# Halving the head groups of two softmax attentions, with a shorter lead and six PSUM banks for the last score columns, in an eight-stage transformer kernel

## The chip, the cores and the metric

The kernel runs on all 8 cores of one Trainium2 chip. Each core takes one sequence of the batch of eight, and the cores don't talk to each other. The metric is the device time in microseconds (us) of the slowest core. Engines: PE is TensorE, DVE is VectorE, ACT is ScalarE, POOL is GpSimd, SP is SyncE.

## The reference

The input is 8 x 512 x 128. Eight blocks follow each other, each with a residual and a layer norm. Three are attentions with 16 heads of width 8, all over 512 tokens:

```python
# A0 (L0): causal, with a decay; A3 (L3): full, low-rank additions to q and v, then an output projection
scores = einsum('bhid,bhjd->bhij', Q, K) / sqrt(8)      # A0 adds -inf above the diagonal and -(i - j)
out = einsum('bhij,bhjd->bhid', softmax(scores), V)
x = layernorm(x + out @ Wo + bo)
# A2 (L2): full, crossed: keys and values come from given tensors, relu on q, k and v, no projection
q, k, v = relu(x @ Wq + bq), relu(keys @ Wk + bk), relu(values @ Wv + bv)
x = layernorm(x + attention(q, k, v) + x)
```

The others are a mixture of experts (L0), a linear attention, a ternary feed-forward, a second mixture of experts (L2) and a layer of fixed weights that ends the program. The change doesn't touch them.

## The kernel before

Everything is unrolled and the order of each engine is written by hand, with semaphores between them. `attention_stage` (L492) runs three times, as A0 (about 13 to 96 us of the profile), A2 (330 to 412 us) and A3 (458 to 538 us). A2 and A3 are the full attentions.

The 16 heads are four groups (`NG`) of four (`GH`), and the 512 tokens are four tiles (`NT`). A head of a group has its own 32 partitions of a 128-row operand: `Qop[g]` and `Kop[g]`. `Kone[g]` holds each head's keys alone on its 32 partitions, so that a 128-row product gives one head's scores. One row of each block is set aside for minus the row maximum.

There are 64 numbered steps (`HEADS`), 16 for each group, and two products of 128x512 for each:

- `rows(n)` (PE, L727): scores of one head for one tile of queries, into one of three banks `psR`. `maximum(n)` (DVE, L895) reduces them to 128 negated maxima in `negmax`.
- `turn_max(g)` (PE, L741): four small products that turn a group's maxima into rows, in the bank `psT`. `take_max(g)` (DVE, L901) adds them into `Qop[g]`.
- `columns(n)` (PE, L756): the scores of a head transposed, for one tile of keys, with the maximum already subtracted, into one of three banks `psC`. ACT takes the exponential into `PT` (L623).
- `weigh(k)` (PE, L772): unit k = (group, tile of keys). The four heads' values times the exponentials, added in the bank `psO`, once for every four steps. After a group ACT copies `psO` (`copy_out`, L610), PE turns it (`turn_out`, L785) and DVE divides (`scale_out`, L907 and L911).

PE's loop for step n issues `rows(n + LEAD)`, then `columns(n)`, with LEAD = 20; at some steps a turn, a weighing or a turn of outputs comes in between. `columns(0)` needs the maxima of the whole first group, 16 steps. The last 20 steps have no rows any more.

Ahead of the loop the eight operands (keys and queries of four groups) are made in turn: PE projects into a ring of five banks, ACT (and in A0 and A3 PE's `lower`, L700) splits off parts, and in A2 DVE writes the operand (`take_operand`, L855). In A2 `take_operand(n // 2 + 2)` sits ahead of every other maximum of the first twelve. DVE makes `Kone[0]` (A2: four casts at L864), POOL the other groups' (L662). After its own DMA-loaded weights arrive, POOL then splits the next stage's weights. The values (L706) are multiplied into `psR[0]` after the third projection, and `rows(0)` waits until DVE has taken them (L878, in A2 also L884).

## Time and profile before

| | us |
|---|---|
| median of 3 runs (lowest, highest) | 551.93 (550.76, 552.13) |
| the profiled execution, its own time | 555.4 |
| span of its slowest core, core 3 | 553.9 |
| spans of the eight cores | 543.4 to 553.9 |
| busy in the span: PE, DVE, ACT, POOL | 462.3, 296.8, 236.1, 116.5 |
| L895 maxima x192, L623 exponentials x192 | 110.7, 95.6 |
| L727 rows x192, L756 columns x192, L772 weighings x384 | 82.2, 76.6, 46.0 |

A row of the timeline is start, duration, engine, line, operation, output<-inputs, shapes, count, and in brackets how long the engine sat idle before it and what ended that. Matmuls are pipelined and their ends are modelled, so the distance between two starts says what one costs PE, not its duration. PEclk is the granted clock of TensorE as a share of 2.4 GHz.

### The profile page before, as it was taken

What the parts mean: (1) busy time and instruction counts of PE and PEld (TensorE: products, weight loads), DVE (VectorE), ACT (ScalarE), POOL (GpSimd) and SP (SyncE); (2) the same over time, 40 slices, a digit from 0 to 9 for tenths busy, and PEclk for the clock granted to TensorE, in tenths of its full rate; (3) what the DMA queues carried; (4) which work ended last, traced back from release to release, by engine and by line L of the source; (5) the groups of instructions that cost most, each with busy time, mean ns of one, the idle gap of its engine ahead of it and who ended that gap; (6) DMA issues with size and microseconds to landing.
All of it is one profiled execution on the core that took longest, in us unless ns stands there. A gap on an engine that the chain in (4) does not pass through costs nothing. (4 is left out here: it accounts for less than half of the span.)

```text
span 553.9 us, 9294 instructions; the slowest of 8 cores (543.4 to 553.9 us)
## 1 busy us (share of the span) xinstructions
PE 462.3 (83%) x2596; PEld 329.2 (59%) x2596; DVE 296.8 (54%) x742; ACT 236.1 (43%) x455; POOL 116.5 (21%) x136
## 2 busy tenths in 40 slices
PE   1999996699999949999967678899958969899952
PEld 0356654588888837999866553445416954545421
DVE  2255641354445464877435568988322454988314
ACT  0445563132232226555322436266732325466730
POOL 6162000443338012000010143800010014300002
PEclk9989998599999978999996789799975997899995
DMA  5200000413253202000005206000000000000000
GB/s 151 63 2 2 1 0 2 132 41 87 86 128 97 58 20 43 2 1 2 1 1 111 67 1 155 0 1 2 0 0 1 2 0 1 1 1 2 0 1 20
DMA packets 22130, 17.80 MB, mean 32 GB/s; under 512 B 5537, under 2 KB 18480, under 8 KB 22082
## 3 DMA queue, kind: packets, MB, share of 16 engines
q1 hardware_dynamic: 21218, 16.43, 11.5%
q10 hardware_dynamic: 864, 0.79, 0.5%
q8 instruction: 24, 0.39, 0.3%
q14 instruction: 24, 0.20, 0.1%
HBM read 16.94 MB, written 0.26 MB: 31 GB/s over the span
## 5 line engine op out<-in xcount | busy, mean ns | idle before, releaser
L895 DVE TENSOR_REDUCE A_negmax<-A_psR 128x1 fp32r<-128x512 f32 (+3 forms) x192 | 110.7, 618 | 32.3 <-PE A_psR L730 18.8
L623 ACT ACTIVATE A_PT<-A_psC 128x512 f32<-128x512 f32 (+3 forms) x192 | 95.6, 549 | 70.4 <-PE A_psC L756 44.8
L727 PE MATMUL A_psR<-g_Kone,A_Qop 128*128 128x512 f32 (+3 forms) x192 | 82.2, 446 | 7.5 <-DVE A_negmax L895 3.9
L247 POOL TENSOR_TENSOR g_rstd<-g_spread,g_minus_half 128x2 f32<-128x2 f32 (+1 forms) x18 | 13.3, 738 | 332.0 <-DVE g_spread L213 311.9
L756 PE MATMUL A_psC<-A_Qop,g_Kone 128*128 128x512 f32 (+3 forms) x192 | 76.6, 420 | 2.6 <-ACT A_PT L623 2.5
L727 PEld LDWEIGHTS A_psR<-g_Kone,A_Qop 128*128 128x128 f32 x192 | 38.7, 204 | 46.8 <-issue 44.0
L1166 ACT ACTIVATE M_gate<-M_psg,gated_weights_M_b 128x512 f32<-128x512 f32 x36 | 24.8, 690 | 61.6 <-PE M_psg L160 61.6
L1374 DVE SCALAR_TENSOR_TENSOR M_act<-M_psa,gated_weights_M_b,M_gate 128x512 f32<-128x512 f32 x36 | 27.0, 751 | 44.5 <-PE M_psY L1219 31.8
L756 PEld LDWEIGHTS A_psC<-A_Qop,g_Kone 128*128 128x128 f32 x192 | 37.9, 201 | 20.0 <-issue 17.0
L772 PE MATMUL g_psX<-A_PT,A_VA 128*32 128x512 f32 (+3 forms) x384 | 46.0, 550 | 2.6 <-ACT A_PT L623 2.2
L1219 PEld LDWEIGHTS M_psY<-gated_weights_M_W,M_act 128*128 128x128 f32 x288 | 38.7, 198 | 2.9
L1219 PE MATMUL M_psY<-gated_weights_M_W,M_act 128*128 128x128 f32 x288 | 38.8, 281 | 0.0
L256 PE MATMUL g_psX<-g_ident,g_xs 128*128 128x128 f32 x32 | 10.5, 413 | 33.4 <-DVE g_xs L239 24.5
L662 POOL CAST g_Kone<-A_Kop 32x512 fp32r<-32x512 f32 x36 | 23.8, 661 | 35.7 <-ACT A_Kop L587 24.1
L1338 DVE SCALAR_TENSOR_TENSOR g_X<-M_psY,M_w,g_X 128x128 f32<-128x128 f32 x80 | 22.7, 341 | 12.8 <-PE M_psY L1219 12.3
L256 PEld LDWEIGHTS g_psX<-g_ident,g_xs 128*128 128x128 f32 x32 | 5.1, 174 | 37.6 <-issue 36.9
L907 DVE RECIPROCAL A_rden<-g_psX 128x16 f32<-128x16 f32 x12 | 3.0, 252 | 42.2 <-PE g_psX L785 42.2
L1021 POOL TENSOR_TENSOR gated_weights_M_W_low<-gated_weights_M_raw,gated_weights_M_W_high 128x768 fp32r<-128x768 f32 x12 | 22.0, 1834 | 1.7
L1219 PEld LDWEIGHTS M_psY<-experts_weights_M_W,M_act 128*128 128x128 f32 x128 | 17.5, 205 | 1.2
L1721 DVE SCALAR_TENSOR_TENSOR L_Q<-L_ex,L_re 64x512 f32<-64x512 f32 x16 | 11.0, 685 | 13.4 <-ACT L_re L1649 13.1
L1018 POOL CAST gated_weights_M_W_high<-gated_weights_M_raw 128x768 fp32r<-128x768 f32 x12 | 9.9, 825 | 36.7 <-DMA gated_weights_M_raw<-L_ffn_We 36.7
L158 PE MATMUL M_psa<-g_xT_low,gated_weights_M_W_high 128*128 128x512 f32 x36 | 17.6, 489 | 0.0
(375 smaller groups left out, 906.1 us busy)
## 6 DMA issues: line engine op xcount, KB each, us to landing
gated_weights_M_raw<-L_ffn_We SPq DMA_DIRECT2D x12, 384.0 KB, 3.9
gated_weights_M_W<-L_ffn_We SPq DMA_DIRECT2D x12, 192.0 KB, 4.2
A_raw_weights<-L_ffn_w SPq DMA_DIRECT2D x2, 512.0 KB, 7.4
experts_weights_M_W<-L_ffn_w SPq DMA_DIRECT2D x8, 128.0 KB, 6.0
M_raw_weights<-L_attn_Wq SPq DMA_DIRECT2D x1, 512.0 KB, 7.3
M_raw_weights<-L_attn_Wk SPq DMA_DIRECT2D x1, 512.0 KB, 8.2
M_raw_weights<-L_attn_Wv SPq DMA_DIRECT2D x1, 512.0 KB, 3.6
eed_forward_weights_L_Wo<-L_attn_Wo SPq DMA_DIRECT2D x1, 512.0 KB, 5.2
```

What stands on the lines that cost most here:

```text
L158: pe.matmul(out, left[0], right[1], start=start, stop=False, skip_group_check=True)
L623: act.activation(PT[k % 2][:, hh, 0:N], psC[n % BANKS][:, 0:N], ACT.Exp).then_inc(exped, 1)
L662: pool.tensor_copy(Kone[g][block(hh), hh, :], Kop[g][block(hh), :]).then_inc(keys_by_pool, 1)
L727: mm = pe.matmul(out[:, 0:N], Qop[g][:, tokens(u)], Kone[g][:, hh, 0:N], start=True, stop=not causal, skip_group_check=True)
L756: mm = pe.matmul(out[:, 0:N], Kone[g][:, hh, tokens(u)], Qop[g][:, lo:T], start=True, stop=not causal, skip_group_check=True)
L772: mm = pe.matmul(psO[block(hh), lo:T], VA[:, u, GH * g + hh, :], PT[k % 2][:, hh, 0:T - lo], start=(u == 0), stop=(u == NT - 1), tile_posi ...
L895: dve.tensor_reduce(negmax[g % 2][:, u, BLOCK * hh:BLOCK * hh + 1], psR[n % BANKS][:, 0:N], AX.X, ALU.max, negate=True).then_inc(maxed, 1)
L1021: pool.tensor_tensor(low, raw, high.bitcast(F32), ALU.subtract).then_inc(self.cut_low, 1)
L1166: act.activation(gate[n % 2][:], psg[n % 2][:], ACT.Gelu, bias=bias)\
L1219: mm = pe.matmul(psY[x % 2][:, t, :], act_[n % RING][:, t * P:(t + 1) * P], weights.second(x)[:, c, :], start=(c == 0 and t == 0), stop=(c ...
L1338: return dve.scalar_tensor_tensor(out=acc[:, t, :], in0=psY[x % 2][:, t, :], scalar=w[:, t, e:e + 1], in1=acc[:, t, :], op0=ALU.mult, op1= ...
L1374: dve.scalar_tensor_tensor(out=act_[n % RING][:], in0=psa[n % 2][:], scalar=bias, in1=gate[n % 2][:], op0=ALU.add, op1=ALU.mult)\
```

## The change

In the full attentions (`halved`) a group's 16 steps come in two halves: first heads 0 and 1 for the four key tiles, then heads 2 and 3 (`place`). Each half is a batch of 8 with its own turn of the maxima, eight turns in place of four. The sum of queries and maxima goes into one of two new tiles `Qmax`, as the second half still needs `Qop` without them. LEAD is 14, and `columns(0)` follows 12 rows; until the lead is reached two rows go with each column. `PT` has four tiles in place of two, and the weighings of a group are at steps 11, 14, 18 and 21 counted from its first (in the last group 11, 13 and after the loop). The values are multiplied after the last projection, into `psO`, and DVE takes them after maximum 14. In A2 the operands of groups 1 to 3 are taken at maxima 2, 5, 20, 24, 36 and 40, two of the four key casts at maxima 4 and 6, and `high` and `whole` have four tiles. `rows(0)` no longer waits for the values.

In all three attentions the last columns (from step 54, in A0 from 48) go through six banks: `psC` and the `psR` that the rows have left. A0 is otherwise as it was. The diff, cut to its core:

```diff
@@ -495,21 +495,30 @@
     NB = 2 * NG
     BANKS = 3
     HEADS, UNITS = NG * NT * GH, NG * NT
-    LEAD = NT * GH + GH
     with ExitStack() as ctx:
         m = Stage(nc, ctx, tag)
         causal, crossed = wts.causal, wts.crossed
+        halved = not causal
+        BATCH = NT * GH // 2 if halved else NT * GH
+        batches = [BATCH * (b + 1) for b in range(HEADS // BATCH)]
+        LEAD = BATCH + (6 if halved else GH)
         xs, xT = G.xs, G.whole
         Qop, Kop = ([m.sb(f"{n}op{g}", [P, T], F32R) for g in range(NG)] for n in "QK")
         Kone = G.Kone
         if later:
             later.place(m)
-        high = [m.sb(f"high{i}", [P, T], F32R) for i in range(2)]
-        whole = [m.sb(f"whole{i}", [P, T]) for i in range(2)]
+        TAKEN = 4 if crossed else 2
+        high = [m.sb(f"high{i}", [P, T], F32R) for i in range(TAKEN)]
+        if crossed:
+            whole = [m.sb(f"whole{i}", [P, T]) for i in range(TAKEN)]
         VA = m.sb("VA", [P, NT, H, BLOCK])
-        PT = [m.sb(f"PT{i}", [P, GH, T]) for i in range(2)]
+        PTS = 4 if halved else 2
+        PT = [m.sb(f"PT{i}", [P, GH, T]) for i in range(PTS)]
         negmax = [m.sb(f"negmax{i}", [P, NT, P], F32R) for i in range(2)]
+        if halved:
+            Qmax = [m.sb(f"Qmax{i}", [P, T], F32R) for i in range(2)]
         Osb, O = m.sb("Osb", [P, T]), m.sb("O", [P, NT, P])
         if not crossed:
...
+        valued = psO if halved else psR[0]
...
+        def place(n):
+            g, i = divmod(n, NT * GH)
+            if halved:
+                half, i = divmod(i, BATCH)
+                return g, i // 2, 2 * half + i % 2
+            return g, i // GH, i % GH
+        def queries(n):
+            return Qmax[n // BATCH % 2] if halved else Qop[n // BATCH]
+        LAST = 54 if halved else 48
+        def column_bank(n):
+            return (psC + psR)[(n - LAST) % (2 * BANKS)] if n >= LAST else psC[n % BANKS]
+        def column_bank_free(n):
+            return n - BANKS + 1 if n < LAST + BANKS else n - 2 * BANKS + 1 if n >= LAST + 2 * BANKS else 0
+        assert LAST % BANKS == 0
+        OPERANDS = (2, 5, 20, 24, 36, 40)
+        WEIGH = {NT * GH * g + n: NT * g + u for g in range(NG)
+                 for u, n in enumerate((11, 14, 18, 21) if g < NG - 1 else (11, 13))}
+        FIRST = BATCH + 4
...
                 for n in range(HEADS):
-                    k, hh = divmod(n, GH)
-                    u = k % NT
-                    if u == 1 and hh == 0 and k >= NT:
-                        copy_out(k // NT - 1)
+                    g, u, hh = place(n)
+                    k = g * NT + u
+                    if g and n % (NT * GH) == (6 if halved else GH):
+                        copy_out(g - 1)
                     N = T - u * P if causal else T
-                    if hh == 0 and k >= 2:
-                        act.wait_ge(weighed, k - 1)
+                    if hh == 0 and k >= PTS:
+                        act.wait_ge(weighed, k - PTS + 1)
                     act.wait_ge(columns_made, n + 1)
-                    act.activation(PT[k % 2][:, hh, 0:N], psC[n % BANKS][:, 0:N], ACT.Exp).then_inc(exped, 1)
+                    act.activation(PT[k % PTS][:, hh, 0:N], column_bank(n)[:, 0:N], ACT.Exp).then_inc(exped, 1)
...
                 def values():
                     src = wts.vT if crossed else xT
+                    if halved:
+                        pe.wait_ge(whole_ready if crossed else op_ready, 4)
                     for t in range(NT):
-                        mm = pe.matmul(psR[0][:, tokens(t)], src[:, tokens(t)], wts.Wv[:], start=True, stop=True)
+                        mm = pe.matmul(valued[:, tokens(t)], src[:, tokens(t)], wts.Wv[:], start=True, stop=True)
...
+                    if crossed and n == 1:
+                        pe.wait_ge(keys_by_vector, 2)
+                    if crossed and n == BATCH:
+                        pe.wait_ge(keys_by_vector, GH)
+                    if n % (NT * GH) == 0:
                         pe.wait_ge(op_ready, 2 * (g + 1))
                         if g:
                             pe.wait_ge(keys_by_pool, GH * g)
                         else:
                             pe.wait_ge(keys_by_vector, 1)
-                    if n == 0:
+                    if n == 0 and not halved:
                         pe.wait_ge(v_ready, 1)
...
-                def turn_max(g):
-                    pe.wait_ge(maxed, NT * GH * (g + 1))
-                    if g > 1:
-                        pe.wait_ge(out_scaled, g - 1)
+                def turn_max(b):
+                    pe.wait_ge(maxed, batches[b])
+                    group = b // 2 if halved else b
+                    if group > 1 and (b % 2 == 0 or not halved):
+                        pe.wait_ge(out_scaled, group - 1)
+                    elif b:
+                        pe.wait_ge(max_in, b)
+                    elif halved:
+                        pe.wait_ge(whole_ready if crossed else op_ready, len(RING))
                     for t in range(NT):
-                        mm = pe.matmul(psT[:, tokens(t)], negmax[g % 2][:, t, :], G.ident_r[:], start=True, stop=True)
+                        mm = pe.matmul(psT[:, tokens(t)], negmax[b % 2][:, t, :], G.ident_r[:], start=True, stop=True)
...
                 def columns(n):
-                    k, hh = divmod(n, GH)
-                    g, u = divmod(k, NT)
+                    g, u, hh = place(n)
                     lo = u * P if causal else 0
                     N = T - lo
-                    if u == 0 and hh == 0:
-                        pe.wait_ge(max_in, g + 1)
-                    if n >= BANKS:
-                        pe.wait_ge(exped, n - BANKS + 1)
-                    out = psC[n % BANKS]
-                    mm = pe.matmul(out[:, 0:N], Kone[g][:, hh, tokens(u)], Qop[g][:, lo:T],
+                    if n % BATCH == 0:
+                        pe.wait_ge(max_in, n // BATCH + 1)
+                    if n < BANKS:
+                        if halved:
+                            pe.wait_ge(whole_ready if crossed else op_ready, len(RING) + n + 1)
+                    elif column_bank_free(n):
+                        pe.wait_ge(exped, column_bank_free(n))
+                    out = column_bank(n)
+                    mm = pe.matmul(out[:, 0:N], Kone[g][:, hh, tokens(u)], queries(n)[:, lo:T],
...
+                    if k == 0 and halved:
+                        pe.wait_ge(v_ready, 1 + crossed)
+                    pe.wait_ge(exped, NT * GH * g + BATCH + 2 * (u + 1) if halved else GH * (k + 1))
...
+                    if halved and n == NB:
+                        turn_max(0)
+                    if n == (NB if halved else 2):
                         values()
                     if n > 2:
-                        for _ in range(min(3 if causal else 2, NT * GH - done)):
+                        for _ in range(min(3 if causal else 2, (FIRST if halved else NT * GH) - done)):
                             rows(done)
                             done += 1
-                pe.wait_ge(op_ready, NB)
-                for n in range(done, LEAD):
-                    rows(n)
-                    if n == NT * GH:
-                        turn_max(0)
+                if not halved:
+                    pe.wait_ge(op_ready, NB)
+                    for n in range(done, LEAD):
+                        rows(n)
+                        if n == NT * GH:
+                            turn_max(0)
+                    done = LEAD
                 for n in range(HEADS):
-                    k, hh = divmod(n, GH)
-                    g, u = divmod(k, NT)
-                    if n + LEAD < HEADS:
-                        rows(n + LEAD)
-                    if (n + LEAD) % (NT * GH) == 2 and g + 1 < NG:
-                        turn_max(g + 1)
+                    g, u, hh = place(n)
+                    target = min(n + LEAD + 1, FIRST + 2 * n if halved else HEADS)
+                    for i in range(done, min(target, HEADS)):
+                        rows(i)
+                        if i - 2 in batches[(0 if not halved else 1):-1] and i > LEAD:
+                            turn_max(batches.index(i - 2))
+                    done = max(done, target)
+                    if n + LEAD == HEADS + 2:
+                        turn_max(len(batches) - 1)
                     columns(n)
-                    if hh == 2 and k:
-                        weigh(k - 1)
-                    if u == 1 and hh == 3 and g:
+                    if halved and n in WEIGH:
+                        weigh(WEIGH[n])
+                    if not halved and hh == 2 and n > GH:
+                        weigh(g * NT + u - 1)
+                    if g and n % (NT * GH) == (9 if halved else 7):
                         turn_out(g - 1)
+                if halved:
+                    weigh(UNITS - 2)
...
+                def take_key(hh):
+                    dve.tensor_copy(Kone[0][block(hh), hh, :], Kop[0][block(hh), :]).then_inc(keys_by_vector, 1)
                 if crossed:
                     take_operand(0)
                     dve.wait_ge(op_ready, 1)
-                    for hh in range(GH):
-                        last = dve.tensor_copy(Kone[0][block(hh), hh, :], Kop[0][block(hh), :])
-                    last.then_inc(keys_by_vector, 1)
+                    take_key(0)
+                    take_key(1)
                     take_operand(1)
...
+                def take_values():
+                    dve.wait_ge(v_made, 1)
+                    dve.wait_ge(filled, 1)
+                    heads = lambda v: v.rearrange("p t (h d) -> p t h d", d=HD)
+                    bias = wts.bv[:].rearrange("p (h d) -> p h d", d=HD).unsqueeze(1).broadcast_to([P, NT, H, HD])
+                    made = dve.tensor_tensor(VA[:, :, :, 0:HD], valued[:].rearrange("p (t h d) -> p t h d", t=NT, d=HD),
+                                             bias, ALU.add)
+                    made.then_inc(v_ready, 1)
...
-                def take_max(g):
-                    dve.wait_ge(max_turned, g + 1)
-                    dve.tensor_tensor(Qop[g][:], psT[:], Qop[g][:].bitcast(F32), ALU.add).then_inc(max_in, 1)
+                def take_max(b):
+                    g = BATCH * b // (NT * GH)
+                    dve.wait_ge(max_turned, b + 1)
+                    if halved and b >= 2:
+                        dve.wait_ge(columns_made, BATCH * (b - 1))
+                    dve.tensor_tensor(queries(BATCH * b)[:], psT[:], Qop[g][:].bitcast(F32), ALU.add).then_inc(max_in, 1)
...
+                if not halved:
+                    take_values()
+                dve.wait_ge(filled, 1)
                 for n in range(HEADS + NT * GH):
                     g, i = divmod(n, NT * GH)
-                    if crossed and n % 2 == 0 and n // 2 + 2 < NB:
-                        take_operand(n // 2 + 2)
+                    if crossed and n in OPERANDS:
+                        take_operand(OPERANDS.index(n) + 2)
+                    if crossed and n in (4, 6):
+                        take_key(n // 2)
                     if n < HEADS:
                         maximum(n)
-                    if i == (g > 1) and g:
+                    if halved:
+                        if n == batches[0]:
+                            take_max(0)
+                        if n == 14:
+                            take_values()
+                        if n - 1 in batches[1:]:
+                            take_max(batches.index(n - 1))
+                    elif i == (g > 1) and g:
                         take_max(g - 1)
-                    if i == 12 and g >= 2:
+                    if i == (6 if halved else 12) and g >= 2:
                         scale_out(g - 2)
```

## Rows read from the trace of the kernel before

**Rows 1.** Stretches of both full attentions, slowest core: busy time and count per engine, clock.

```profile
core 3: us, PE busy (x) PEld busy (x) DVE busy (x) ACT busy (x) POOL busy (x), PEclk, DMA share, GB/s
...
356.00:391.90 35.90, 35.72 (x186) 19.31 (x184) 30.31 (x51) 24.35 (x47) 2.63 (x2) 0.98 0.01 1
...
474.90:480.40 5.50, 3.58 (x13) 1.97 (x13) 5.21 (x9) 0.00 (x0) 1.49 (x3) 1.00 0.00 1
480.40:484.10 3.70, 3.70 (x10) 2.76 (x9) 3.30 (x6) 2.23 (x4) 0.00 (x0) 0.54 0.00 0
```

**Rows 2.** Timeline of PE in A3, two units and one with a turn of maxima.

```profile
485.13 1.06 PE L772 MATMUL g_psX<-A_PT,A_VA 128*32 128x512 f32 x8
...
486.69 0.39 PE L727 MATMUL A_psR<-g_Kone,A_Qop 128*128 128x512 f32 x1
...
487.15 0.39 PE L727 MATMUL A_psR<-g_Kone,A_Qop 128*128 128x512 f32 x1
...
488.20 1.06 PE L772 MATMUL g_psX<-A_PT,A_VA 128*32 128x512 f32 x8
...
491.72 1.07 PE L772 MATMUL g_psX<-A_PT,A_VA 128*32 128x512 f32 x8
```

**Rows 3.** Timeline of PE, the last columns and weighings of A2.

```profile
399.94 0.60 PE L785 MATMUL g_psX<-g_ident,A_Osb 128*128 128x128 f32 x4
400.30 1.11 PE L756 MATMUL A_psC<-A_Qop,g_Kone 128*128 128x512 f32 x3
401.34 1.06 PE L772 MATMUL g_psX<-A_PT,A_VA 128*32 128x512 f32 x8
...
404.08 1.07 PE L772 MATMUL g_psX<-A_PT,A_VA 128*32 128x512 f32 x8
...
406.41 1.07 PE L772 MATMUL g_psX<-A_PT,A_VA 128*32 128x512 f32 x8 [0.84 <-ACT A_PT L623]
```

**Rows 4.** Timeline of PE, the last weighing of A3.

```profile
531.75 1.06 PE L772 MATMUL g_psX<-A_PT,A_VA 128*32 128x512 f32 x8 [0.84 <-ACT A_PT L623]
```

**Rows 5.** Timeline of all engines, the start of A2.

```profile
335.50 1.71 DVE L864 CAST g_Kone<-A_Kop 32x512 fp32r<-32x512 f32 x4
...
337.92 0.68 DVE L878 TENSOR_TENSOR A_VA<-A_psR,middle_weights_cross_bv 128x512 f32<-128x512 f32 x1
...
338.75 0.70 PE L727 MATMUL A_psR<-g_Kone,A_Qop 128*128 128x512 f32 x2 [1.81 <-DVE A_VA L878]
...
339.05 0.75 DVE L855 SCALAR_TENSOR_TENSOR A_Kop<-A_high,e_weights_cross_low_mask,A_whole 128x512 fp32r<-128x512 f32 x1
...
339.71 1.28 DVE L895 TENSOR_REDUCE A_negmax<-A_psR 128x1 fp32r<-128x512 f32 x2
```

**Rows 6.** Timeline of all engines, the start of A3.

```profile
463.99 1.05 PE L706 MATMUL A_psR<-late_weights_lora_Wv,g_xT_whole 128*128 128x128 f32 x8
...
466.06 0.71 PE L727 MATMUL A_psR<-g_Kone,A_Qop 128*128 128x512 f32 x2
...
472.35 0.63 PE L727 MATMUL A_psR<-g_Kone,A_Qop 128*128 128x512 f32 x2
...
472.85 5.50 DVE L895 TENSOR_REDUCE A_negmax<-A_psR 128x1 fp32r<-128x512 f32 x9 [0.26 <-PE A_psR L727]
...
477.89 0.64 PE L741 MATMUL g_psX<-g_ident_r,A_negmax 128*128 128x128 f32 x4 [0.73 <-DVE A_negmax L895]
...
478.64 0.69 DVE L901 TENSOR_TENSOR A_Qop<-g_psX,A_Qop 128x512 fp32r<-128x512 f32 x1 [0.29 <-PE g_psX L741]
...
480.38 0.46 PE L756 MATMUL A_psC<-A_Qop,g_Kone 128*128 128x512 f32 x1
```

**Rows 7.** Timeline of PE, the last weighing of A0.

```profile
88.29 0.43 PE L772 MATMUL g_psX<-A_PT,A_VA 128*32 128x128 f32 x8 [0.52 <-ACT A_PT L623]
```

**Rows 8.** Timeline of DVE, the last maxima and the last turn of A2.

```profile
389.75 2.09 DVE L895 TENSOR_REDUCE A_negmax<-A_psR 128x1 fp32r<-128x512 f32 x3
392.83 0.69 DVE L901 TENSOR_TENSOR A_Qop<-g_psX,A_Qop 128x512 fp32r<-128x512 f32 x1 [0.99 <-PE g_psX L741]
```

More of the change, by code:

```diff
@@ L558, in take_whole @@
                     act.wait_ge(projected, n + 1)
-                    if n >= 2:
-                        act.wait_ge(op_ready, n - 1)
-                    act.activation(whole[n % 2][:], bank(n)[:], ACT.Relu, bias=sides[s][1][:, g:g + 1])\
+                    if n >= TAKEN:
+                        act.wait_ge(op_ready, n - TAKEN + 1)
+                    act.activation(whole[n % TAKEN][:], bank(n)[:], ACT.Relu, bias=sides[s][1][:, g:g + 1])\
                        .then_inc(whole_ready, 1)
                     act.wait_ge(whole_ready, n + 1)
-                    act.activation(high[n % 2][:], whole[n % 2][:], ACT.Copy).then_inc(high_ready, 1)
+                    act.activation(high[n % TAKEN][:], whole[n % TAKEN][:], ACT.Copy).then_inc(high_ready, 1)
                 def take_high(n):
@@ new lines, in _ @@
+                for n in range(HEADS):
+                    g, u, hh = place(n)
+                    target = min(n + LEAD + 1, FIRST + 2 * n if halved else HEADS)
[6 more added lines that the diff above has]
+                        turn_max(len(batches) - 1)
+                    columns(n)
+                    if halved and n in WEIGH:
[3 more added lines that the diff above has]
+                    if g and n % (NT * GH) == (9 if halved else 7):
@@ L854, in take_operand @@
                     dve.wait_ge(high_ready, n + 1)
-                    dve.scalar_tensor_tensor(out=sides[s][2][g][:], in0=high[n % 2][:].bitcast(F32),
-                                             scalar=wts.low_mask[:, sides[s][3]:sides[s][3] + 1], in1=whole[n % 2][:],
+                    dve.scalar_tensor_tensor(out=sides[s][2][g][:], in0=high[n % TAKEN][:].bitcast(F32),
+                                             scalar=wts.low_mask[:, sides[s][3]:sides[s][3] + 1],
+                                             in1=whole[n % TAKEN][:],
                                              op0=ALU.mult, op1=ALU.add).then_inc(op_ready, 1)
+                def take_key(hh):
+                    dve.tensor_copy(Kone[0][block(hh), hh, :], Kop[0][block(hh), :]).then_inc(keys_by_vector, 1)
                 if crossed:
@@ L872, in _ @@
                     last.then_inc(keys_by_vector, 1)
-                dve.wait_ge(v_made, 1)
-                dve.wait_ge(filled, 1)
-                heads = lambda v: v.rearrange("p t (h d) -> p t h d", d=HD)
-                bias = wts.bv[:].rearrange("p (h d) -> p h d", d=HD).unsqueeze(1).broadcast_to([P, NT, H, HD])
-                made = dve.tensor_tensor(VA[:, :, :, 0:HD], psR[0][:].rearrange("p (t h d) -> p t h d", t=NT, d=HD),
-                                         bias, ALU.add)
-                made.then_inc(v_ready, 1)
@@ L886, in maximum @@
                 def maximum(n):
-                    k, hh = divmod(n, GH)
-                    g, u = divmod(k, NT)
+                    g, u, hh = place(n)
                     N = (u + 1) * P if causal else T
+                    b = n // BATCH
                     dve.wait_ge(rows_made, n + 1)
-                    if u == 0 and hh == 0 and g >= 2:
-                        dve.wait_ge(max_turned, g - 1)
-                    dve.tensor_reduce(negmax[g % 2][:, u, BLOCK * hh:BLOCK * hh + 1], psR[n % BANKS][:, 0:N], AX.X,
+                    if n % BATCH == 0 and b >= 2:
+                        dve.wait_ge(max_turned, b - 1)
@@ L896, in maximum @@
+                    dve.tensor_reduce(negmax[b % 2][:, u, BLOCK * hh:BLOCK * hh + 1], psR[n % BANKS][:, 0:N], AX.X,
                                       ALU.max, negate=True).then_inc(maxed, 1)
-                def take_max(g):
-                    dve.wait_ge(max_turned, g + 1)
-                    dve.tensor_tensor(Qop[g][:], psT[:], Qop[g][:].bitcast(F32), ALU.add).then_inc(max_in, 1)
+                def take_max(b):
[4 more added lines that the diff above has]
+                    dve.tensor_tensor(queries(BATCH * b)[:], psT[:], Qop[g][:].bitcast(F32), ALU.add).then_inc(max_in, 1)
```

15 lines of the change are left out of this document (5 added, 10 removed).

## Prediction

> **What bounds the kernel now.** I read the clocks and spans of the cores, then the busy time of the stretches of A2 and A3, then the timeline of each engine in them. In the loop of A2 PE is busy 35.72 of 35.90 us and DVE 30.31 [rows 1]: while rows and columns go together, PE sets the pace. A rows and a columns matmul together cost PE 0.46 us (486.69 to 487.15), and a unit of four steps with its weighing 3.07 (485.13 to 488.20), so a weighing costs 3.07 - 4 x 0.46 = 1.23 us. A unit with a turn of maxima takes 3.52, so a turn costs 0.45 [rows 2]. A turn of outputs costs 0.36 to the next columns, and I take 0.43 with the switch back. Once the rows have ended a unit takes 2.74 us (401.34 to 404.08), where PE has only 4 x 0.23 + 1.23 = 2.15 to do: columns wait for exponentials that free three banks, exponentials for PE to leave a weighing. The last weighing starts at 406.41, after 0.84 us of idleness [rows 3]; in A3 at 531.75 [rows 4]. I use these two starts as the finish line, for the copy, turn, division and norm behind them don't change.
>
> So a shorter path must come from PE's idle time: ahead of `columns(0)`, and in the tail. The change takes no rows, columns, weighing or exponential away.
>
> **A2, up to columns(0).** DVE casts four keys in 1.71 us from 335.50, then takes the operand, then the values (337.92 to 339.05, 1.13), and PE's first rows, at 338.75, had waited for the values [rows 5]. Two casts fewer bring the second operand to 335.50 + 0.86 = 336.36, done 0.75 later, so `rows(0)` starts near 337.25. The first maximum follows about 0.5 later, as 472.35 to 472.85 in A3 [rows 6], at 337.8. A maximum costs 5.50 / 9 = 0.61 [rows 6], an operand 0.66 (339.05 to 339.71) [rows 5]. Eight maxima, two operands and two casts are 4.9 + 1.3 + 0.9 = 7.1: the first batch is done at 344.9. PE then has a turn (0.45), the values (1.05 [rows 6]) and two rows (0.46), and `columns(0)` starts at 347.0. DVE in this time takes maximum 8, waits for the turn (0.75 from its start, 477.89 to 478.64 [rows 6]), adds the maxima (0.69), and starts maximum 10 at about 347.1.
>
> **A2, steps 0 to 10.** Nothing but rows, columns and one turn are on PE here, 24 x 0.23 + 0.45 = 6.0 us. DVE has more: `rows(24)`, ahead of `columns(10)`, waits for maximum 21, so twelve maxima (7.3), the values (1.13), one take of maxima (0.69) and one operand (0.66), 9.8 us. DVE sets this phase: `columns(10)` at 347.1 + 9.8 + 0.3 = 357.2.
>
> **A2, from there to the last weighing.** PE has 39 pairs (17.9), 14 columns alone (3.2) and the rest of columns(10) (0.2), fifteen weighings (18.5), six turns of maxima (2.7) and three of outputs (1.3): 43.8 us. DVE needs 0.61 for a pair where PE needs 0.46, but only in the five or six steps without a weighing (22 to 26 and so on), and it enters them with three empty banks `psR`, worth 3 x 0.61. The two operands, the takes and the division that fall there are covered by the weighing at each end. So I cost the alternation at nothing; were the cover gone, it would be 3 x 0.7 us for each stage. In the tail `weigh(12)` at step 59 waits for four exponentials behind a copy of the outputs: I add 1.0. The six banks let PE run ahead, so that the 0.59 a unit of the old tail is gone. The last weighing starts at 357.2 + 44.8 = 402.0, before it was 406.41: **-4.4 us**. Four more turns (4 x 0.45 = 1.8) are in it.
>
> **A3.** Here `rows(0)` waited for the values too, which took PE 1.05 us in the midst of the projections (463.99), and starts at 466.06 [rows 6]. Without them I put rows about 0.5 earlier. The ninth and tenth rows then are at 472.35 - 0.5 = 471.85; 0.47 for them, a wait for ACT until 472.7 and a `lower` to 473.2; turn, values and two rows 1.95: `columns(0)` at 475.2, against 480.38 [rows 6]. DVE starts maximum 10 at 475.35; twelve maxima, values (0.69) and a take are 8.7: `columns(10)` at 484.4. With 43.8 + 1.0 the last weighing is at 529.2, against 531.75 [rows 4]: **-2.5 us**. Of 5.2 us won at the start, half goes to DVE's phase and to the turns, since PE's own work from `columns(0)` on is longer by eight rows, 1.8 of turns and the values.
>
> **A0.** Only the banks of the last columns change. PE's last weighing waits 0.52 us for ACT, which starts nothing new behind it [rows 7]. The gain is at least nothing and at most that wait and as much again at the columns ahead; I take **-0.5**.
>
> **The rest.** The longer `PT`, `Qmax` and `high` cost no instruction. POOL's casts of the later groups' keys follow operands taken later, and its split of the next stage's weights follows these; POOL is busy 2.63 us of the loop's 35.90 [rows 1], so both are covered. Without that cover the next stage would start late by at most these splits. ACT's operands of groups 2 and 3 wait in four tiles and not on its queue. No DMA is added or moved.
>
> **Sum.** 4.4 + 2.5 + 0.5 = 7.4 us off the profiled execution's 555.4, so 548.0. The median of the runs is 551.93, 3.5 lower, so I put the same difference there: **544.5 us**.
>
> **Rivals.**
> *DVE waits at each turn.* DVE is in order, and at a turn it has nothing but to wait for PE: 0.99 us at the last turn of A2 [rows 8], and PE waited 0.73 for it at the first of A3 [rows 6]. If DVE stood 0.99 at each of the seven turns behind `columns(0)`, it would be the bound. A2: 347.1 + 54 x 0.61 + 1.13 + 4 x 0.66 + 7 x 0.69 + 7 x 0.99 = 395.6 for maximum 63, then 9.6 of PE's work (a turn, 12 columns, four weighings, a turn of outputs, the 1.0 wait): 405.2. A3: 475.35 + 32.9 + 0.7 + 4.8 + 6.9 + 9.6 = 530.3. That is -1.2, -1.5 and -0.5, 548.7 us in all. It decides from about 0.5 us of wait a turn. For it: the turn sits behind two more maxima only. Against: in mid-loop the turn came without a DVE gap of note, as PE's 3.52 us unit shows [rows 2].
>
> *The clock falls (the other side).* Ahead of the low stretch of A3 PE was busy 3.58 of 5.50 us; then the clock was granted at 0.54, near the lower level of 1.2 GHz, for 3.70 us [rows 1]. In steps 0 to 10 PE now has 6.0 us of work in 9.3 to 10.2, a share like that before the fall. If the clock falls at step 10, the weighings come in the low stretch. Each microsecond of it costs half of one where PE sets the pace. At 10 us in each stage it costs 10 in all: 554.5 us, slower; it cancels the gain from 7.4 us a stage. The one stretch shown here is half of that, and costs 3.7, for 548.2.
> The Trainium skill (TensorE: Matmul & The Clock Gate, section "A second HAM failure mode: psum-queue depth-cycling") says that a PE which idles briefly and often between groups of matmuls, because it cycles through PSUM banks, makes the clock swing between its two levels. By that rule the three banks `psR` under a shorter lead would bring this rival about; by the loop's granted clock of 0.98 [rows 1], where both rings have three banks, they wouldn't.
>
> *The first phase isn't held by DVE.* If PE alone counted from `columns(0)`, 49.6 + 1.0 us of work end at 397.6 in A2 and 525.8 in A3: -8.8, -6.0, -0.5, 536.6 us. DVE's 9.8 us of instructions speak against it.
>
> *The change doesn't do what it says:* losses at bank switches and the new `weigh` order eat the whole 7.4, 551.9 us. It needs 0.11 us at each of 64 steps of A2; PE's wait for exponentials is near nothing in the loop, so little speaks for it.
>
> **How the numbers follow.** Forecast 0.58 (its own range 541.5 to 547.5, by the 2.1 a stage that the alternation may lose and about as much that PE's phases may give back); DVE at the turns 0.13; the clock 0.15, a third of it each faster, within and slower; the first phase free 0.06; nothing gained 0.08. The range takes in the forecast, DVE at the turns and the short fall of the clock, and reaches toward the free first phase: 540.0 to 550.0. A measurement of this kernel can't tell 0.3% (1.7 us, so 550.3 to 553.6) from no change. Faster by over 0.3% is 0.58 + 0.13 + 0.06 + 0.05 = 0.82, within it 0.08 + 0.05 = 0.13, slower 0.05.
>
> **What would show it.** In the profile after: `columns(0)` of A2 some 9 us ahead of its old place and of A3 5; DVE without a gap up to maximum 21; then PE without one, groups of 16 steps at 13.6 us; a tail without waits on ACT but one; eight turns a stage. Gaps of DVE behind each L741 would be the first rival, a granted clock near a half after the first columns the second. If PE's groups take over 14.5 us, my covered alternation was wrong.

## The result and the profile after

The changed kernel took 543.21 us, the median of 4 runs (541.44 to 544.73), beside 551.52 of the kernel before: ratio 0.9849 [0.9814, 0.9884], 8.3 us faster. In its profiled execution, of 542.66 us, the eight spans go from 534.9 to 541.1 us; before they went from 543.4 to 553.9. A few runs below had cores whose clock in the loop of A2 was granted at 0.81; they are left out of the segments.

The page of the changed kernel, busy time of each engine:

```profile
PE 457.1 (84%) x2628; PEld 325.6 (60%) x2628; DVE 303.4 (56%) x750; ACT 236.7 (44%) x455; POOL 115.4 (21%) x136
```

The lines have moved: rows L773, maxima L970, turn of maxima L794, taking them L980, columns L812, weighing L831, turn of outputs L844, values L749 and L953, VectorE's key cast L933, POOL's L702. A segment runs from one start to another in the timelines, "(10)" is `columns(10)`, "wl" the start of a stage's last weighing.

| segment, us | before | after | forecast |
|---|---|---|---|
| A0: columns(0) to wl | 47.5 to 50.0 | 47.26, 48.83 on one core | -0.5 |
| A2: first projection to rows(0) | 7.75 | 6.41 | -1.5 |
| A2: rows(0) to columns(0) | 17.26 | 11.77 (10.87 on core 3) | 9.75 |
| A2: columns(0) to (10) | 6.7 to 6.8 | 10.1 | 10.2 |
| A2: columns(10) to wl | 43.7 | 45.3 | 44.8 |
| A2: columns(0) to wl | 50.50 | 55.40 | 55.0 |
| A3: first projection to rows(0) | 7.71 mean | 7.33 (7.56 on core 3) | -0.5 |
| A3: rows(0) to columns(0) | 14.3 to 15.0 | 9.31 | 9.7 |
| A3: columns(0) to wl | 50.5 to 51.4 (6.7 to 7.5, then 43.85) | 54.15 (9.33 + 44.83) | 54.0 (9.2 + 44.8) |
| A0's wl to A2's first projection | 238.2 to 242.7 | 238.9 to 240.8 | unchanged |
| A2's wl to A3's first projection | 48.2 to 51.9 | 46.95 to 50.8 | unchanged |

Stretches of the changed kernel, core 0 (start:end, length, busy time and count per engine, granted clock, DMA), which answer to [rows 1]: the start of A2, then both stages before and behind `columns(10)`. The last two rows are of core 3, for the same work as the first two.

```profile
332.00:336.00 4.00, 2.51 (x7) 0.80 (x5) 3.87 (x7) 2.74 (x5) 1.46 (x3) 1.00 0.01 2
336.00:340.00 4.00, 3.62 (x17) 3.07 (x17) 3.04 (x6) 0.27 (x1) 0.00 (x0) 0.73 0.00 0
340.00:344.00 4.00, 3.37 (x10) 1.65 (x8) 3.89 (x8) 2.20 (x4) 0.00 (x0) 0.85 0.00 0
...
339.61:349.80 10.19, 8.14 (x29) 4.80 (x27) 10.08 (x18) 5.36 (x10) 1.35 (x3) 0.92 0.00 0
349.80:395.00 45.20, 44.19 (x252) 22.06 (x251) 32.80 (x57) 30.89 (x58) 11.51 (x12) 1.00 0.01 1
458.60:467.90 9.30, 7.75 (x28) 4.33 (x27) 9.07 (x16) 5.25 (x10) 1.15 (x2) 1.00 0.00 1
467.90:512.80 44.90, 44.04 (x254) 22.04 (x254) 31.04 (x54) 30.88 (x58) 0.00 (x0) 1.00 0.01 1
...
333.69:337.69 4.00, 2.51 (x7) 0.82 (x5) 3.87 (x7) 2.74 (x5) 1.47 (x3) 1.00 0.02 6
337.69:341.69 4.00, 3.50 (x20) 2.51 (x19) 3.60 (x7) 0.87 (x2) 0.00 (x0) 1.00 0.00 0
```

Up to `columns(10)` DVE is busy 10.08 of 10.19 us and PE 8.14: DVE's phase. Behind it PE is busy 44.19 of 45.20 at a clock of 1.00: PE's phase. From `rows(0)` on only the start of A2 shows a lower clock, 0.73, behind a stretch in which PE was busy 2.51 of 4.00 us. That stretch alone doesn't bring it: core 3 was busy the same 2.51 of 4.00, and its clock stayed at 1.00.

Timeline of that start on core 0, changed kernel, beside [rows 5]; in brackets the idle time and its releaser:

```profile
331.62 2.10 POOL L702 CAST g_Kone<-A_Kop 32x512 fp32r<-32x512 f32 x3 [0.43 <-POOL g_Kone L702]
331.68 0.83 DVE L933 CAST g_Kone<-A_Kop 32x512 fp32r<-32x512 f32 x1
...
333.26 1.00 DVE L926 SCALAR_TENSOR_TENSOR A_Qop<-A_high,e_weights_cross_low_mask,A_whole 128x512 fp32r<-128x512 f32 x1
...
334.89 0.42 DVE L933 CAST g_Kone<-A_Kop 32x512 fp32r<-32x512 f32 x1
...
335.57 1.08 PE L773 MATMUL A_psR<-g_Kone,A_Qop 128*128 128x512 f32 x2 [0.86 <-DVE g_Kone L933]
...
336.89 0.63 PE L794 MATMUL g_psX<-g_ident_r,A_negmax 128*128 128x128 f32 x4 [0.24 <-DVE A_negmax L970]
...
337.36 1.59 PE L749 MATMUL g_psX<-middle_weights_cross_Wv,middle_weights_cross_vT 128*128 128x128 f32 x8
...
339.61 0.63 PE L812 MATMUL A_psC<-A_Qmax,g_Kone 128*128 128x512 f32 x1
```

The third key cast takes 0.83 us while POOL casts and the fourth 0.42 without it; the operand between them takes 1.00 instead of 0.75. The values take 1.59 us at the lower clock, and 1.05 at the full one [rows 6].

PE at the end of A2 and A3, core 0, changed kernel, beside [rows 3, 4]:

```profile
390.53 1.06 PE L831 MATMUL g_psX<-A_PT,A_VA 128*32 128x512 f32 x8 [0.76 <-ACT A_PT L663]
...
393.83 2.23 PE L831 MATMUL g_psX<-A_PT,A_VA 128*32 128x512 f32 x16
...
511.59 2.23 PE L831 MATMUL g_psX<-A_PT,A_VA 128*32 128x512 f32 x16
```

The last two weighings now go back to back; the wait for ACT has moved to 390.53. From `columns(51)` to the last weighing it is 9.76 us, before and after.

### The profile page after: what moved, and what is told of

It reads as the page before. It is cut to its first block and busy times, and to the rows that moved or that the text cites. A ratio compares the mean times of both kernels' runs of the same rounds, so it can differ in the third digit from the quotient of the medians.

```text
span 541.1 us, 9419 instructions; the slowest of 8 cores (534.9 to 541.1 us)
## 1 busy us (share of the span) xinstructions
PE 457.1 (84%) x2628; PEld 325.6 (60%) x2628; DVE 303.4 (56%) x750; ACT 236.7 (44%) x455; POOL 115.4 (21%) x136
## 5 line engine op out<-in xcount | busy, mean ns | idle before, releaser
L970 DVE TENSOR_REDUCE A_negmax<-A_psR 128x1 fp32r<-128x512 f32 (+3 forms) x192 | 110.4, 618 | 26.7 <-PE A_psR L776 17.6
L663 ACT ACTIVATE A_PT<-A_psC 128x512 f32<-128x512 f32 (+3 forms) x177 | 89.2, 548 | 61.6 <-PE A_psC L812 38.7
L773 PE MATMUL A_psR<-g_Kone,A_Qop 128*128 128x512 f32 (+3 forms) x192 | 79.9, 433 | 7.1 <-DVE A_negmax L970 4.7
L773 PEld LDWEIGHTS A_psR<-g_Kone,A_Qop 128*128 128x128 f32 x192 | 37.4, 196 | 46.1 <-issue 44.2
L831 PE MATMUL g_psX<-A_PT,A_VA 128*32 128x512 f32 (+3 forms) x384 | 46.0, 551 | 2.8 <-ACT A_PT L663 2.0
L812 PE MATMUL A_psC<-A_Qmax,g_Kone 128*128 128x512 f32 x120 | 48.0, 412 | 0.0
L1310 PEld LDWEIGHTS M_psY<-gated_weights_M_W,M_act 128*128 128x128 f32 x288 | 37.2, 191 | 2.9
L1310 PE MATMUL M_psY<-gated_weights_M_W,M_act 128*128 128x128 f32 x288 | 37.4, 274 | 0.0
L702 POOL CAST g_Kone<-A_Kop 32x512 fp32r<-32x512 f32 x36 | 22.4, 623 | 60.5 <-DVE A_Kop L926 32.2
L812 PEld LDWEIGHTS A_psC<-A_Qmax,g_Kone 128*128 128x128 f32 x120 | 22.4, 191 | 9.4 <-issue 7.3
L812 PE MATMUL A_psC<-A_Qop,g_Kone 128*128 128x512 f32 (+3 forms) x57 | 22.5, 407 | 0.0
L1812 DVE SCALAR_TENSOR_TENSOR L_Q<-L_ex,L_re 64x512 f32<-64x512 f32 x16 | 11.0, 686 | 14.6 <-ACT L_re L1740 14.3
L831 PEld LDWEIGHTS g_psX<-A_PT,A_VA 128*32 128x32 f32 x384 | 7.8, 107 | 16.4 <-issue 15.6
```

Of the source, the lines that this page charges most:

```text
L663: act.activation(PT[k % PTS][:, hh, 0:N], column_bank(n)[:, 0:N], ACT.Exp).then_inc(exped, 1)
L702: pool.tensor_copy(Kone[g][block(hh), hh, :], Kop[g][block(hh), :]).then_inc(keys_by_pool, 1)
L773: mm = pe.matmul(out[:, 0:N], Qop[g][:, tokens(u)], Kone[g][:, hh, 0:N], start=True, stop=not causal, skip_group_check=True)
L812: mm = pe.matmul(out[:, 0:N], Kone[g][:, hh, tokens(u)], queries(n)[:, lo:T], start=True, stop=not causal, skip_group_check=True)
L831: mm = pe.matmul(psO[block(hh), lo:T], VA[:, u, GH * g + hh, :], PT[k % PTS][:, hh, 0:T - lo], start=(u == 0), stop=(u == NT - 1), tile_po ...
L970: dve.tensor_reduce(negmax[b % 2][:, u, BLOCK * hh:BLOCK * hh + 1], psR[n % BANKS][:, 0:N], AX.X, ALU.max, negate=True).then_inc(maxed, 1)
```

## The experiments

Segments are measured as above. Kernels of one series share its runs of the kernel before.

**Both kernels again.** On another chip, 5 rounds; no edit.

> The changed kernel once more. From the first rows to the last weighing the stages repeat: first columns to last weighing 55.4 us in A2 and 54.15 in A3 on every core. The time outside the attentions is the question. If it depends on where TensorE's low clock falls (theory), the blocks between A0's last weighing and A2's first projection take 238.9 to 243 us and the one between A2's last weighing and A3's first projection 47.0 to 52 us, differently on different cores, as in the kernel before. If the change itself shortened them (rival), they stay near 238.9 and 47.0 on most cores, and the ratio is again 0.985.

> The kernel before once more. Theory (the low clock falls anywhere): the block between A2 and A3 again takes values spread over 48.2 to 51.9 us, some cores near the 47.0 of the changed kernel. Rival (the change shortened it): no core under 48.2. The attention stages repeat to 0.1 us where the clock is the same: 17.26 and 50.5 us in A2, 14.3 and 50.5 or 51.4 in A3.

Measured: 544.35 us against 553.72, ratio 0.983 [0.980, 0.986]. The segments of A2 and A3 came out as in the table. The blocks whose code the change leaves alone did not: A2's wl to A3's first projection took 47.0 to 50.8 us (mean 49.1) in the changed kernel and 48.2 to 51.4 (49.3) before; A0's wl to A2's first projection 238.4 to 242.1 (239.4) and 239.3 to 242.5 (240.5). The theory put down for the kernel before failed: its cores were to come near 47.0 behind A2, and none of the eight came under 48.2, as the rival had it. But in the changed kernel only three of eight cores were near 47.0, not most, and the ratio was no worse for a mean of 49.1 in that block. So the gain in the stages is firm, and what the change does to the blocks behind it is not settled.

**Six banks alone.** The kernel before, with the columns of steps 48 and on, and so their exponentials, in six banks in all three attentions:

```
+LAST = 48
...
-                    out = psC[n % BANKS]
+                    out = column_bank(n)
```

> The kernel before, with nothing changed but the six banks for the columns from step 48, in all three attentions. Theory as predicted: each unit of the last sixteen columns in A2 and A3 goes from 2.74 to about 2.2 us, so first columns to last weighing 50.5 less 1.5 to 2.5 us in each, and A0 less 0.3: 3.5 to 5 us in all. Rival (PE only meets the exponentials later): under 0.7 us for a stage, since the last weighing waits for the last exponential anyway.

Measured: 551.53 against 553.72 us, ratio 0.9958 [0.9929, 0.9988]. Columns(0) to wl: A0 -0.33, A2 50.50 to 49.94, A3 to 50.65 (from `columns(10)` on, where the clock is the same, 43.85 to 43.27). PE at the end of A2 in this kernel, core 6:

```profile
402.80 1.06 PE L780 MATMUL g_psX<-A_PT,A_VA 128*32 128x512 f32 x8
403.79 0.50 PE L764 MATMUL A_psR<-A_Qop,g_Kone 128*128 128x512 f32 x1
405.13 1.06 PE L780 MATMUL g_psX<-A_PT,A_VA 128*32 128x512 f32 x8 [0.84 <-ACT A_PT L631]
```

The last weighing waits 0.84 us for ACT as in [rows 3]: with more banks PE meets the exponentials later, not less. The rival holds: under 0.7 us a stage.

**The change without the banks.** `LAST = 54 if halved else 48` becomes `LAST = 66`.

> The changed kernel with three banks to the end in all three attentions. If the six banks gave what the prediction's tail assumed, first columns to last weighing grow by 1 to 2 us in A2 and A3 (55.4 and 54.15 before the edit) and by 0.3 in A0 (47.26). If not, by under 0.5 us, because PE has four weighings to do among the last twelve columns and is the bound itself.

Measured: A0 +0.32, A2 55.48, A3 54.17. In A2 the changed kernel has 55.50 on the core whose clock stayed at 1.00, as two cores' did here, so both differences are nothing. In the halved stages the banks give nothing; in A0 they give 0.3.

**POOL's casts later.** In A2 POOL waits for VectorE's four keys:

```
+    if crossed:
+        pool.wait_ge(keys_by_vector, GH)
     for g in range(1, NG):
```

> The changed kernel, but in A2 GpSimd starts its casts of the keys only when VectorE has done its four. Theory (in the changed kernel VectorE's third key cast takes 0.83 us and the operand behind it 1.00, against 0.42 and 0.75 elsewhere, because GpSimd casts at the same time): these go back to 0.42 and 0.75, and first rows to first columns in A2 falls from 11.77 by about 0.7 us. Rival (PE's queue sets that time: projections and the wait for keys): it stays within 0.2 us. A3 stays at 9.31 and 54.15.

Measured: rows(0) to columns(0) 10.19 to 10.28 us (cores 0, 1, 4, 5) where 10.86 was the best before; the start of maximum 0 to the end of maximum 7 took 7.48 instead of 8.14. Timeline of core 4:

```profile
334.21 0.42 DVE L935 CAST g_Kone<-A_Kop 32x512 fp32r<-32x512 f32 x1
...
335.38 0.75 DVE L928 SCALAR_TENSOR_TENSOR A_Qop<-A_high,e_weights_cross_low_mask,A_whole 128x512 fp32r<-128x512 f32 x1
...
337.39 2.82 POOL L704 CAST g_Kone<-A_Kop 32x512 fp32r<-32x512 f32 x4 [11.81 <-DVE g_Kone L935]
```

Cast and operand are back at 0.42 and 0.75: 0.41 + 0.25 = 0.66, the whole gain against cores at the same clock. Columns(0) to wl stayed 55.5. But the block behind A2 took 49.4 to 50.9 us on these cores (50.8 in the changed kernel on core 3, which has the 10.87), so the end of the kernel hardly came sooner.

**Operands later.** `OPERANDS`, (2, 5, 20, 24, 36, 40), becomes (2, 5, 22, 25, 36, 40), so that no operand lies between `columns(0)` and `columns(10)`.

> The changed kernel, with the operands of group 2 in A2 taken at maxima 22 and 25 in place of 20 and 24. Theory (VectorE sets the pace of steps 0 to 10, PE that of the rest): columns(0) to columns(10) falls by the one operand that leaves this phase, 0.66 us, and first columns to last weighing from 55.4 to about 54.8. Rival (PE's queue or the exponentials set that phase too): no change over 0.15 us. If the casts by GpSimd come too late for rows(32), it grows.

Measured: columns(0) to (10) 9.53 instead of 10.19 us, but to columns(11) 10.79 as before, and 55.47 to the end. DVE's 0.66 is given back one step later.

**Values later.** `values()` behind `columns(2)`, taken at maximum 18.

> The changed kernel, with the values multiplied behind columns(2) in both full attentions, not ahead of rows(10), and taken at maximum 18. First rows to first columns falls by what the values cost PE there, 1.05 to 1.25 us, in A2 (11.77) and A3 (9.31). Theory (VectorE sets steps 0 to 10): of that only VectorE's own wait for rows(10) is won, so first rows to last weighing falls by about 0.5 us in each. Rival (PE sets them): the whole 1.05 to 1.25.

Measured: A2 rows(0) to columns(0) 10.7 us, then 57.6 to 57.8 to wl: +2.2; A3 9.12 and 54.45. Stretches and timeline of core 1, changed as above:

```profile
338.00:342.00 4.00, 3.55 (x9) 2.25 (x8) 3.92 (x7) 1.20 (x2) 0.00 (x0) 0.51 0.00 0
342.00:346.00 4.00, 4.00 (x19) 3.58 (x19) 2.23 (x5) 1.20 (x2) 0.00 (x0) 0.64 0.00 0
```

```profile
342.17 1.91 PE L749 MATMUL g_psX<-middle_weights_cross_Wv,middle_weights_cross_vT 128*128 128x128 f32 x8
...
344.68 1.29 DVE L972 TENSOR_REDUCE A_negmax<-A_psR 128x1 fp32r<-128x512 f32 x2 [1.77 <-PE A_psR L773]
```

Neither theory held. In A2 the values fell into a stretch at 0.51 and 0.64 of the clock and DVE, which sets this phase, stood still for 1.77 us behind them. A3 had the full clock and shows the rest: `columns(0)` came only 0.2 us sooner, not 1.05, and what followed took 0.3 longer. Without the values PE simply waits at `columns(0)` for DVE's take of the maxima, here in A2 on core 0:

```profile
340.19 0.76 PE L812 MATMUL A_psC<-A_Qmax,g_Kone 128*128 128x512 f32 x1 [0.53 <-DVE A_Qmax L982]
```

**The lead.** 11 rows and, with an 8 in place of the 3, 16:

```
-        LEAD = BATCH + (6 if halved else GH)
+        LEAD = BATCH + (3 if halved else GH)
...
-                        if i - 2 in batches[(0 if not halved else 1):-1] and i > LEAD:
+                        if i - 2 in batches[(0 if not halved else 1):-1] and i > (14 if halved else LEAD):
```

> The changed kernel with LEAD 11 in place of 14. Theory (the turn of a batch is hidden by the six rows beyond the batch): with three it isn't, columns(8), (16) and so on wait for the take of the maxima by up to 1 us each, and first columns to last weighing grow by 1 to 4 us in A2 and A3 even though columns(0) to columns(7) need fewer maxima (about 1.9 us sooner). Rival (the lead costs more than it hides): both stages get shorter by 1 us or more.

> The changed kernel with LEAD 16 in place of 14. Theory (at 14 the turns are hidden in PE's phase): nothing more to hide; columns(10) waits for two maxima more, 1.2 us, of which 0.46 comes back because PE has done two rows more: first columns to last weighing 0 to 0.8 us longer in A3 (54.15). Rival (turns still cost waits at 14): 0.5 us or more shorter.

Measured, columns(0) to wl: lead 11 gave 58.0 in A2 (+2.6) and 58.05 in A3 (+3.9). Its `columns(8)` came 1.2 to 1.4 us sooner, and in A3 each later batch of eight columns took 0.6 to 1.6 us longer. The reason put down, that columns wait for the take of the maxima, shows once; more of PE's waits there are for exponentials (A3, core 4, from `columns(0)` to wl: total, times, longest):

```profile
PE A_psC L812 <- ACT A_PT L663: 4.0, 6, 0.8
...
PE A_psC L812 <- DVE A_Qmax L980: 1.0, 1, 1.0
```

The changed kernel has neither. What makes them is not worked out. Lead 16 should have cost 0 to 0.8 us and cost more: 60.2 (+4.8) in A2, and in A3 58.8 (+4.6), or 60.4 on three cores whose clock fell to a mean of 0.97. The timeline of A3 with lead 16, core 4, has the place:

```profile
490.12 0.60 PE L844 MATMUL g_psX<-g_ident,A_Osb 128*128 128x128 f32 x4
490.83 0.26 DVE L986 RECIPROCAL A_rden<-g_psX 128x16 f32<-128x16 f32 x1 [1.40 <-PE g_psX L844]
491.19 0.29 DVE L990 TENSOR_TENSOR A_O<-g_psX,A_rden 128x128 f32<-128x128 f32 x1
491.40 1.88 DVE L970 TENSOR_REDUCE A_negmax<-A_psR 128x1 fp32r<-128x512 f32 x3
...
492.22 0.47 PE L773 MATMUL A_psR<-g_Kone,A_Qop 128*128 128x512 f32 x1 [1.50 <-DVE A_negmax L970]
```

The division sits behind maximum 38 in DVE's order. Two rows further ahead, DVE reaches it before PE has turned the outputs, waits 1.40 us, and PE's next rows then wait 1.50 for a bank. The waits of A3 from `columns(0)` to wl, first with lead 16 on core 4, then the changed kernel on core 0:

```profile
DVE A_rden L986 <- PE g_psX L844: 6.9, 3, 4.1
...
PE A_psR L773 <- DVE A_negmax L970: 4.7, 5, 1.5
```

```profile
DVE A_Qmax L980 <- PE g_psX L794: 3.3, 5, 1.4
DVE A_rden L986 <- PE g_psX L844: 2.8, 3, 2.4
...
PE A_psR L773 <- DVE A_negmax L970: 1.3, 3, 0.5
```

Of the 4.6 us, 1.6 were lost ahead of `columns(10)` (10.9 us instead of 9.33) and 3.0 behind it. These 3.0 are two waits of 1.50 like the one shown, behind the divisions of the first and the second group; the changed kernel's three waits of this kind all lie ahead of `columns(10)`.

**Halves in A2 alone.** `halved = not causal` becomes `halved = crossed`, and `LAST` 66 in the other two, so three banks there.

> The changed kernel with the halved order in A2 alone: A3 and A0 in their old order with three banks. A2 as in the changed kernel (11.8 or 10.9, then 55.4), A3 as before (14.3 or 15.0, then 50.5 to 51.4), A0 47.55. Theory (A2 gives 2.0 us by itself, the blocks outside vary with the clock): ratio 0.990 to 1.000. Rival (the shorter blocks outside are a lasting effect of the new A2): the block between A2 and A3 is at 47.0 on most cores and the ratio is 0.988 or less.

Measured: ratio 0.9917 [0.9887, 0.9947], with A2's loop at a clock of 0.81 on six cores of the profiled execution. On cores 6 and 7 A2 was as in the changed kernel (10.86 and 11.77, then 55.4) and A3 as before (14.3 to 15.0, 50.7 to 51.2). The block between them took 50.8 and 47.0 us. A3's clock from `columns(0)` on was back at a mean of 0.97 on all eight cores, where the halved order has 1.00. So the two stages' gains are separate. And the order bears on A3's clock: behind `columns(0)` it fell on 28 of 32 cores in the four runs with the old order there (both of the kernel before, the banks alone, this one), and on none of 64 with the halved order and a lead of 14.

**POOL's casts and the operands together.** The edit of POOL's wait, and `OPERANDS` (2, 5, 24, 27, 36, 40).

> The changed kernel; in A2 GpSimd's casts wait for VectorE's, and the operands of group 2 are taken at maxima 24 and 27. Theory: VectorE's work ahead of the first weighing decides when PE's own pace begins; moving both operands behind it takes 0.66 us off columns(0) to the last weighing (55.5 to 54.85), where the move to 22 only shifted it by one step. With the casts, first rows to first columns is 10.2 again. Rival (GpSimd's casts for group 2 then come too late for rows(32), or PE was the bound anyway): 55.5 or more. Ratio to the kernel before: 0.980 to 0.983 if the blocks outside stay as they were, but they move by up to 4 us with the low clock.

> The same kernel as e9: in A2 GpSimd's casts wait for VectorE's, and the operands of group 2 are taken at maxima 24 and 27. On cores whose clock in A2's loop is 2.4 GHz, theory: first rows to first columns 10.2 to 10.6 (changed kernel 10.9 to 11.8) and first columns to last weighing 54.8 (55.4 to 55.5), so A2 is shorter by 1.3 us at the same clock. Ratio to the kernel before 0.978 to 0.985: the 1.3 us are 0.0024, less than the interval of such a ratio. Rival (PE was the bound anyway, and the 0.66 seen at the lower clock doesn't show): 55.4 or more.

In the first run the loop of A2 ran at a clock of 0.81 on most cores. Stretch of core 6:

```profile
350.00:395.00 45.00, 45.00 (x219) 24.16 (x219) 33.86 (x57) 27.83 (x51) 12.54 (x14) 0.81 0.01 1
```

A2 took 10.57 and 60.58 there, 0.67 and 0.67 less than cores of other kernels at that clock. At the full clock, 5 rounds: 543.41 against 551.98, ratio 0.9853 [0.9815, 0.989], no better than the change itself. Rows(0) to columns(0) was 10.2 on all cores, the rest 55.3 (-0.1 to -0.2, not -0.6): `columns(11)` was 0.66 sooner and `columns(26)` only 0.19, since DVE has the moved operands behind it. All eight cores kept the full clock up to `columns(0)`, as the four did with POOL later alone, while the changed kernel did on one core in eight; so most cores won 1.6 us there. The block behind A2 took 49.2 to 51.0 us (mean 49.5, against 48.3 and 49.1 in the changed kernel's two runs) and gave back much of it.

## Why the prediction was right, and where it wasn't

The median was forecast at 544.5 us and measured at 543.2, but that is partly luck. The three terms were too large by 2.7 us together: -2.0 in A2 and -2.4 in A3 (means over the cores), -0.3 in A0 (cores without a low clock there), 4.7 instead of 7.4. The rest came from blocks that the forecast had left unchanged.

**A3** came out close in each segment: `rows(0)` 0.4 earlier (0.5), 9.31 (9.7), DVE's phase 9.33 (9.2), PE's phase 44.83 (44.8). Half of what the start won went to the turns and to eight rows more behind `columns(0)`, as worked out. Two things under these numbers were not foreseen. The values, priced at 1.05 us on the way to `columns(0)`, lie almost wholly beside DVE's take of the maxima (moving them away gave 0.2). And about 0.7 of the 2.4 us is clock: before, five cores of eight lost 0.7 to 0.9 us to a low clock behind `columns(0)` and two lost 0.7 ahead of it, and the changed kernel none. On cores 0 to 2, at 1.00 in both kernels, `rows(0)` to the last weighing went from 64.8 to 63.5, 1.4 less.

**A2, up to columns(0)** is the step that failed: the stage gave -2.0 instead of -4.4, and most of what is missing lies here. From `rows(0)` it took 11.77 us on seven cores where 9.75 were forecast. 0.66 is POOL's casts beside VectorE's, which I had called covered: they hide as work on POOL's queue, but slow VectorE's cast and operand, which set this phase (shown by the run with POOL later). 0.9 is the lower clock, 10.87 against 11.77 on cores without and with it. About 0.4 is PE and DVE waiting for each other, as the 0.86 at 335.57, and 0.1 the first maximum. Behind `columns(0)` the stage took 0.4 more than forecast, and 0.5 is the alternation I costed at nothing: columns(10) to (26) took 14.07 us in A2 and 13.69 in A3, later groups 13.6 to 13.7 as forecast.

**The tail.** "The 0.59 a unit of the old tail is gone" was wrong. The banks alone give 0.55 a full attention and, in the halved stages, nothing. The sum of A3 came out all the same, since the way from `columns(51)` to the last weighing is 9.76 us either way; that ACT's exponentials set it is read from the waits, no run changed them.

**The rivals.** DVE waits at the turns, 3.3 us in five waits in A3, yet PE waits only 1.3 us for it; such waits cost whole microseconds only with other leads. The clock fell before `columns(0)` in A2, not in the loop (1.00), so it cost 0.9 us and not 10, and in A3 the change took a low stretch away. Three banks `psR` and three `psC` under a shorter lead didn't make the clock swing in the loop: the swing that the Trainium skill describes in the section named with that rival did not show in the loops' 45 us. The first phase was DVE's: an operand less on DVE shortened it by 0.66.

**The rest of the gain**, 8.3 - 4.7 = 3.6 us, lies where nothing was changed: A0's wl to A2 is 1.4 us shorter (means of two runs of 8 cores), A2's wl to A3 1.1, and A0's loop 0.7 beside its 0.3. Such code takes 238.2 to 242.7 and 46.95 to 51.9 us from core to core, with the stretches of low clock in other places. Ahead of A2 the time goes with the clock and not with the kernel: at a mean granted clock of 0.90 the block took 240.87 us before (core 4) and 240.84 after (core 3), at 0.91 239.3 before (core 6) and 238.9 to 239.2 after. In the two runs of each kernel, 13 of 16 cores of the changed one were at 0.91 or more there, and 5 of 16 before. Whether the new end of A2 shortens the block behind it lastingly stays open. For it: values near 47 came only with the halved order in A2. Against it: kernels that shortened A2 by another 0.7 us or more had the block at 49.2 to 51.0. That the low clock makes these differences is argued from the rows of each core; no run held the clock fixed.

## What to carry to other kernels

When two engines alternate and each sets a phase, a shorter lead gains only in the first, and the second gives back its turns and its moved rows: write both phases down before summing. Work in an in-order queue, such as a division, is placed for one lead; change the lead by two and its wait reaches the other engine. And add to the cost of "covered" work what it does to an engine on the path, then measure by segments: a gain of 1 us ahead of unchanged code can vanish in it.

## What the runs showed of the hardware

VectorE's 32x512 cast from SBUF to SBUF took 0.83 us beside a running POOL cast and 0.42 without, its operation on two such tiles 1.00 and 0.75, while each of those POOL casts took 0.60 to 0.62, as elsewhere. In the kernel before it was the other way round, core 3:

```profile
340.91 0.74 DVE L855 SCALAR_TENSOR_TENSOR A_Qop<-A_high,e_weights_cross_low_mask,A_whole 128x512 fp32r<-128x512 f32 x1
340.97 1.15 POOL L662 CAST g_Kone<-A_Kop 32x512 fp32r<-32x512 f32 x1 [0.44 <-POOL g_Kone L662]
```

Whichever began second was lengthened: VectorE's cast began 0.06 us behind POOL's and got 0.41 longer, its operation 0.15 behind and got 0.25 longer, POOL's cast here 0.06 behind and got 0.55 longer. A maximum beside a POOL cast took 0.69, and 0.68 without. The Trainium skill (SBUF — State Buffer, "Who interferes with whom") says that VectorE and GpSimd share a pair of ports under an exclusive lock, that a VectorE cast in a two-port mode and an operation with two SBUF inputs use it and a reduction never does, and that whoever issues first keeps it while the other blocks. The trace agrees, by these numbers, as to who is hit and in which order; whether the cast was in a two-port mode no run shows.

The clock was granted at 0.81 in A2's loop on some cores, where `columns(0)` to the last weighing took 61.25 us, and at 1.00 on the others of the same run, where it took 55.5. The Trainium skill (TensorE: Matmul & The Clock Gate, "Seeing it yourself") tells of a peak-current limiter that takes a whole die to 13/16. The level, 13/16, agrees with 0.81. The whole die does not: with POOL's casts later, cores 2 and 3 of one die and 6 and 7 of the other were at 0.81 from 355 to 390 us, and cores 0, 1, 4 and 5 at 1.00, so here it took pairs of cores.
